# Value products of an attention layer: four heads in one entry instead of one, in a software-pipelined kernel

### Which function is being tuned?

```python
scores = jnp.einsum('bhqd,bhkd->bhqk', q, k) / jnp.sqrt(HD)
scores = scores + beta * adj_e
scores = jnp.where(adj_e > 0, scores, -9000000000000000.0)
probs = jax.nn.softmax(scores, axis=-1)
out = jnp.einsum('bhqk,bhkd->bhqd', probs, v)
```

### What was edited?

A V unit now stands for a chunk: it waits for the transposed probabilities of four heads and does their 16 products in one go, so a turn has three V units for twelve. The four transposed heads are kept at once: two in `prT` as before, two in the low halves of staging tiles 2 and 1, which the query and key projections use at the end of a turn. Waits are adapted: the copies of T units wait for the V unit of the chunk before, the copies into the two staging tiles also for the stores from them, and the projections' staging waits for the value products. The list of units is in another order throughout. Of it, the parts around the last two heads of a turn are shown.

```diff
+        prT_of = [prT[:, 0, :, :], prT[:, 1, :, :]] + [
+            stage[:, n, 1, :].bitcast(F32).rearrange("p (b n) -> p b n", b=GB) for n in (NT - 1, NT - 2)]
 ...
 # ScalarE, unit A
+                    if i in (NT - 2, NT - 1):
+                        if some(n := g * DC):
+                            eng.wait_ge(o_mm, n)
 ...
 # ScalarE, unit T
-                    if some(n := g * NQ + q - 1):
+                    if some(n := g * DC + q // HPC):
                         eng.wait_ge(o_mm, n)
-                    eng.activation(prT[:, q % 2, :, :], bank_t[:, :], ACT.Copy).then_inc(pt_sb, 1)
+                    if q in (2, 3):
+                        eng.wait_ge(st_qk[(NT - 1, NT - 2)[q - 2]], (g + 1) * (32 * 2))
+                    eng.activation(prT_of[q % HPC], bank_t[:, :].rearrange("p (b n) -> p b n", b=GB),
+                                   ACT.Copy).then_inc(pt_sb, 1)
 ...
 # TensorE, unit V
-                    q = u[1]
-                    c, j = divmod(q, HPC)
-                    eng.wait_ge(pt_sb, g * NQ + q + 1)
-                    if q == 0:
+                    c = u[1]
+                    eng.wait_ge(pt_sb, g * NQ + HPC * (c + 1))
+                    if c == 0:
                         eng.wait_ge(v_sb, (g + 1) * GB)
-                    if j == 0:
-                        if some(n := g * DC + c):
-                            eng.wait_ge(att_ok, n)
-                    for b in range(GB):
-                        last = eng.matmul(bank_o[b * HD:(b + 1) * HD, j * N:(j + 1) * N], v[:, b, q, :],
-                                          prT[:, q % 2, b, :], start=True, stop=True)
+                    if some(n := g * DC + c):
+                        eng.wait_ge(att_ok, n)
+                    for j in range(HPC):
+                        for b in range(GB):
+                            last = eng.matmul(bank_o[b * HD:(b + 1) * HD, j * N:(j + 1) * N], v[:, b, c * HPC + j, :],
+                                              prT_of[j][:, b, :], start=True, stop=True)
                     last.then_inc(o_mm, 1)
 ...
 # the list of units, from T9 to the transposes D
-        (0, ("T", 9)), (0, ("Q", 11)), (1, ("P", 0)), (-1, ("H", 1, 1)), (0, ("V", 8)), (0, ("T", 10)),
-        (-1, ("E", 1, 0)), (1, ("P", 1)), (0, ("V", 9)), (-1, ("H", 1, 2)), (-1, ("E", 1, 1)), (0, ("T", 11)),
-        (0, ("V", 10)), (0, ("V", 11)), (-1, ("H", 1, 3)), (1, ("P", 2)), (0, ("O", 2)), (-1, ("C", 1, 0)),
-        (0, ("X", 0)), (1, ("A", 0)), (-1, ("C", 1, 1)), (0, ("X", 1)), (-1, ("C", 1, 2)), (1, ("A", 1)),
-        (-1, ("C", 1, 3)), (0, ("D", 0)), (0, ("D", 1)), (0, ("D", 2)), (-1, ("F", 0)), (1, ("A", 2)),
+        (-1, ("M", 1, 1)), (0, ("O", 1)), (0, ("Q", 10)), (0, ("T", 9)), (-1, ("H", 1, 1)), (0, ("Q", 11)),
+        (1, ("Z", 0)), (0, ("T", 10)), (-1, ("H", 1, 2)), (1, ("P", 0)), (0, ("T", 11)), (-1, ("E", 1, 0)),
+        (-1, ("H", 1, 3)), (-1, ("E", 1, 1)), (1, ("P", 1)), (0, ("V", 2)), (1, ("P", 2)), (0, ("O", 2)),
+        (-1, ("C", 1, 0)), (0, ("X", 0)), (1, ("Z", 1)), (-1, ("C", 1, 1)), (1, ("A", 0)), (0, ("X", 1)),
+        (1, ("A", 1)), (-1, ("C", 1, 2)), (-1, ("C", 1, 3)), (0, ("D", 0)), (0, ("D", 1)), (0, ("D", 2)),
```

More of the change, by code:

```diff
@@ L527, in unit @@
                     eng.wait_ge(pt_mm, g * NQ + q + 1)
-                    if some(n := g * NQ + q - 1):
+                    if some(n := g * DC + q // HPC):
                         eng.wait_ge(o_mm, n)
-                    eng.activation(prT[:, q % 2, :, :], bank_t[:, :], ACT.Copy).then_inc(pt_sb, 1)
+                    if q in (2, 3):
+                        eng.wait_ge(st_qk[(NT - 1, NT - 2)[q - 2]], (g + 1) * (32 * 2))
+                    eng.activation(prT_of[q % HPC], bank_t[:, :].rearrange("p (b n) -> p b n", b=GB),
+                                   ACT.Copy).then_inc(pt_sb, 1)
                 elif u[0] == "O":
                     c = u[1]
-                    eng.wait_ge(o_mm, g * NQ + HPC * (c + 1))
+                    eng.wait_ge(o_mm, g * DC + c + 1)
                     if c == 0:
@@ L616, in unit @@
                     eng.wait_ge(v_mm, g * GB + b + 1)
-                    if some(n := g * NQ):
+                    if some(n := g * DC):
                         eng.wait_ge(o_mm, n)
```

### What does the profiler show before the change?

One profiled execution on the slowest core, in us unless ns is written; L12 is line 12 of the kernel. 1 busy time (PEld: TensorE's weight loads), 2 busy tenths in 40 slices (PEclk: granted clock), 3 DMA queues, 4 the chain that ended last, 5 costly groups with the idle time before them and its releaser, 6 DMA issues.

```text
span 1572.8 us, 30417 instructions
## 1 busy us (share of the span) xinstructions
PE 1493.4 (95%) x9376; PEld 1246.2 (79%) x9376; DVE 1175.6 (75%) x2476; ACT 777.6 (49%) x2401; POOL 291.1 (19%) x255
## 2 busy tenths in 40 slices
PE   5699999999999999999999999999999999999874
PEld 4478788888878888887888888788887878888663
DVE  4647877868687787878778787787878778787755
ACT  2626537273653737356273644628364472726421
POOL 1511212112121211212111121211112121111110
PEclk9699999999999999999999999999999999999987
DMA  9646462645736265473735547263564726456010
GB/s 328 227 161 228 148 240 98 231 152 173 259 134 234 88 228 184 151 269 117 246 103 213 200 147 264 103 237 134 197 219 147 247 108 224 141 187 227 28 61 20
DMA packets 119499, 279.30 MB, mean 178 GB/s; under 512 B 8880, under 2 KB 21168, under 8 KB 119472
## 3 DMA queue, kind: packets, MB, share of 16 engines
q1 hardware_dynamic: 119472, 278.96, 50.8%
HBM read 153.10 MB, written 125.83 MB: 177 GB/s over the span
## 4 chain that ended last, share of the span: by engine, by line
PE 85%; issue 6%; DVE 3%; ACT 2%; DMA 2%; POOL 1%; SPq 0%; ACTq 0%; DVEq 0%; POOLq 0%
PE bank_p L806 36%; PE bank_o L806 10%; PE bank_s L806 8%; PE bank_t L863 6%; PE bank_s L854 4%; PE bank_c L944 4%; PE bank_u L944 4%; PE bank_o L875 4%; PE bank_c L955 3%; PE bank_p L955 3%; PE bank_o L883 1%; ACT pr L579 1%; DMA qk<-qk_scr 1%; ACT prT L530 1%; DVE hl L683 1%
## 5 line engine op out<-in xcount | busy, mean ns | idle before, releaser
L522 ACT ACTIVATE pr<-pr,nmax 128x128 f32<-128x128 f32 x768 | 297.3, 393 | 99.2 <-DVE nmax L636 98.2
L631 DVE SCALAR_TENSOR_TENSOR pr<-bank_s,bias 128x512 f32<-128x512 f32 x192 | 132.1, 688 | 78.3 <-PE bank_t L863 59.1
L806 PE MATMUL bank_p<-hT_hi,w_hi 128*128 128x512 f32 x432 | 179.3, 415 | 5.3 <-POOL hT_lo L472 3.9
L806 PE MATMUL bank_p<-hT_hi,w_lo 128*128 128x512 f32 x432 | 172.7, 400 | 0.0
L806 PE MATMUL bank_p<-hT_lo,w_hi 128*128 128x512 f32 x432 | 172.4, 399 | 0.0
L554 ACT ACTIVATE nT_hi<-bank_p 128x512 fp32r<-128x512 f32 x144 | 85.4, 593 | 155.7 <-PE bank_p L806 155.7
L676 DVE TENSOR_TENSOR nT_lo<-bank_p,nT_hi 128x512 fp32r<-128x512 f32 x144 | 98.8, 686 | 83.2 <-ACT nT_hi L554 83.2
L449 POOL TENSOR_TENSOR xn<-xn,stage 128x512 f32<-128x512 f32 x48 | 61.6, 1283 | 536.4 <-DVE stage L645 536.4
L522 ACT ACTIVATION_READ_ACCUMULATOR pr<-pr,nmax 128x1 f32 x768 | 147.0, 191 | 0.0
L636 DVE TENSOR_REDUCE nmax<-pr 128x4 f32<-128x512 f32 x192 | 131.8, 686 | 6.6
L530 ACT ACTIVATE prT<-bank_t 128x512 f32<-128x512 f32 x192 | 113.4, 591 | 46.3 <-PE bank_t L863 44.2
(11 more groups left out here) (148 smaller groups left out, 3758.4 us busy)
## 6 DMA issues: line engine op xcount, KB each, us to landing
qk_scr<-stage SPq DMA_DIRECT2D x192, 512.0 KB, 3.6
qk<-qk_scr SPq DMA_DIRECT2D x192, 512.0 KB, 4.7
cs<-xT_in SPq DMA_DIRECT2D x16, 768.0 KB, 7.3
xn<-xn_in SPq DMA_DIRECT2D x16, 768.0 KB, 6.2
out_dram<-xn SPq DMA_DIRECT2D x16, 768.0 KB, 6.5
pr<-out_dram SPq DMA_DIRECT2D x16, 768.0 KB, 4.3
out_dram<-cs SPq DMA_DIRECT2D x16, 768.0 KB, 4.8
adj<-adj_in SPq DMA_DIRECT2D x16, 256.0 KB, 5.7
```

What stands on the lines that cost most here:

```text
L522: last = eng.activation(pr[:, q % 3, b, :], pr[:, q % 3, b, :], ACT.Exp, bias=nmax[:, q % 3, b:b + 1], accum_out=rsum[:, c, b, j:j + 1])
L631: eng.scalar_tensor_tensor(out=pr[:, q % 3, :, :], in0=bank_s[q % 2][:, :].rearrange("p (b n) -> p b n", b=GB), scalar=float(1.0 / np.sqrt ...
L806: last = eng.matmul(out, a(c), b(c), start=(c == 0 and n == 0), stop=(c == DC - 1 and n == 2))
```

### How fast was the old version?

| | before |
|---|---|
| median of 3 runs | 1575.15 us (1574.15 to 1575.37) |
| the profiled execution | 1574.53 us, its span 1572.8 us |
| TensorE matmul busy | 1493.4 us (95%), mean granted clock 0.979 |
| VectorE, ScalarE, GpSimd busy | 1175.6, 777.6, 291.1 us |
| stretch 700 to 797 us | TensorE 96.13 of 97.00 us busy, VectorE 74.78, ScalarE 52.35, granted clock 1.00 |
| TensorE idle before value products (line 875), whole span | 24.6 us in 94 places with nothing waited for ("issue"); 16.7 us in 34 places until ScalarE's copy to `prT` |

### What did the forecast say?

TensorE was taken to bound the turn: 2.5 us removed (2.2 us for stretches, plus the 0.33 us wait) less 0.8 us of new wait left about 1.7 us a turn, 27 us in 16 turns, so 1548 us, between 1531 and 1567 us.

### What happened to the run time?

Change in run time: -1.7%.

With the change the kernel takes 1549.26 us (median, 1548.48 to 1552.4) against 1575.26 us before; the ratio is 0.9831, 95% interval 0.9818 to 0.9844. That is 26.0 us less. The granted clock is 1.00 in the middle of both traces, so the difference is one of work and waits.

What follows compares the result with a forecast made beforehand.

Steps and rivals of the forecast that it cites:

- The mechanism: TensorE, busy 96.13 of 97.00 us, bounds the turn; the time follows what the change does to distances between its entries.
- The price of the stretches: TensorE's V units: eight stretches less a turn, each at 0.14 + 0.17 us, 2.5 us, taken as 2.2 us.
- eleven stretches: Stretches of value products in a turn before the change, two neighbours already joined; three after it.
- a cautious cut from 2.5 to 2.2 us: Stretches' saving lowered because some entries into value products are cheaper, since other units precede them.
- The wait for the last head's copy: Before the last head's products: 0.33 us a turn goes, since a projection now stands between its transpose and the products.
- The new wait before the transposes of O: Behind the third V unit, TensorE waits for ScalarE's copy of the bank: 1.18 less 0.36 us, so 0.8 us.
- the order for neutral: Residual and norm up to D keep the same work beside them; no new wait beyond the 0.8 us before O.

### Why was the prediction right, and where it was off?

The forecast was 1548 us; the kernel takes 1549.26 us. TensorE bounds nearly the whole turn (one pass of the loop, one group of four graphs) before and after, and the time moved by what its entries lie apart. The mechanism was right. That the number is so close is in part luck, since terms that were missing on both sides nearly cancelled.

**The main cause.** The value products (unit V) use the array in column parts of 128x32, all other matmuls the full 128x128. Each stretch of value products, a run of them with nothing else between, has a price of its own, for the way into column parts and back. Joining four heads brings ten stretches a turn down to three. With only the joining made, in the old order, the kernel took 1564.2 us, 11.3 us less than before, and its turn, waits taken out, was 1.67 us shorter: 0.24 us for each of seven stretches. With three stretches more in the changed kernel it took 1563.63 us against 1549.26 us, and with twelve single heads in the new order 1610.07 us. Those give 0.28 and 0.30 us a stretch, once the waits that these orders added or removed are reckoned. That it is the change of shape, and not the visit as such, was shown by taking the same products at full width in the kernel before, which then no longer computes the attention: the units around them became 1.21 us a turn shorter, and the step from a projection to a value product fell from 0.33 to the usual 0.23 us. A lone head's extra of 0.14 us inside the unit went too: two heads together took 1.78 us there, twice the 0.89 us of one. The Trainium skill says in "TensorEngine Tiling (Array Packing)", section Key Properties, that changing the tiling mode drains the engine; these distances agree with it.

**The price of the stretches, 2.2 us a turn forecast.** The mechanism was right; count and price were both too high. I counted eleven stretches before, where the trace has ten, and took 0.31 us for each, where the runs show 0.24 to 0.30; a cautious cut from 2.5 to 2.2 us made up for part of that. The seven stretches of the joining gave 1.67 us. The full change is worth 2.32 us a turn once its waits, told below, are set apart (1.84 + 0.79 + 0.34 + 0.20 - 0.53 - 0.32), so 0.65 us come with the new order. Between the timelines of the two kernels with joined units, about 0.3 us of it lie in cheaper ways in. Scores or a projection stand ahead of the value products in the new order. Transposes stood ahead of two of the three units in the old one, and they cost 0.2 us more there than before another unit, while scores cost at most 0.06 and a projection 0.12 us more. Another 0.14 us is a wait of the old order: the transposes of the fourth head come 1.62 us behind the unit in front of them instead of 1.48, since they wait for ScalarE's exponential. In the timeline of TensorE's weight loads of the kernel with the joining alone:

```profile
699.64 0.42 PEld L871 LDWEIGHTS bank_t<-ident,pr 128*128 128x128 f32 x4 [0.18 <-ACT pr L527]
```

The remaining 0.2 us are small differences at other places, and no run isolated any of these parts.

**The wait for the last head's copy, 0.33 us forecast.** Before the change the last head's products waited for ScalarE to copy their transposed operand. That wait is 0.53 us. The idle time that the profile writes beside an entry leaves out part of what the wait costs; the distance of starts holds all of it: 1.11 us for the last two heads where two joined ones take 0.58. Another 0.32 us was not in the sum: the transposes of the attention's output (unit O), then the first context product waiting 0.21 us for VectorE, took 0.81 us and now take 0.49.

**The new wait before the transposes of O, 0.8 us forecast.** It measured 0.79 us. But the prediction put it on TensorE's account alone, and I then expected other work to fill it, which was wrong. When TensorE did a context product in it, the kernel took 1548.74 us, the same: the transposes behind the norm (unit D) then waited for VectorE. The normalising of the residual begins 5.83 us behind the transposes of O in one kernel and 5.84 us in the other. There the turn is bound by the chain from the last value products through ScalarE, TensorE, GpSimd and VectorE, with TensorE's work just fitting beside it.

**Left out: the new order's own part.** The sum took the order for neutral beside its one new wait. The joining alone gives 11.3 of the 26.0 us, since in the old order the last V unit waits 1.31 us a turn for ScalarE's copy. Moving only that unit behind the next projection gave 1567.05 us and no gain. The wait turned into one for VectorE, whose weighting of the second layer's attention stood too late in the list: the projection lost 1.09 us. In the full change this weighting stands earlier, and the projection loses 0.34 us. Yet the new order with single heads was 34.6 us slower than before, of which 22.3 us are a wait that the places chosen for them made. So the order adds 14.9 us to what the joining gives, and without the joining it gave nothing in the one placement that ran. No single move was shown to hold the order's part.

Beside the 0.34 us of that projection, the order brings one more wait that the sum lacked, 0.20 us. It stands before the first projection N behind the transposes D. N needs the low parts of the transposed graphs, which VectorE makes by a subtraction (`hT_lo`). VectorE's timeline before, and after the change:

```profile
737.64 0.55 DVE L706 BATCH_NORM_STATS2 st<-cs 128x6 f32<-128x384 f32 x1
738.11 0.67 DVE L670 TENSOR_TENSOR hT_lo<-bank_t,hT_hi 128x512 fp32r<-128x512 f32 x1
...
725.98 1.02 DVE L713 BATCH_NORM_STATS2 st<-cs 128x6 f32<-128x384 f32 x2
726.91 0.69 DVE L677 TENSOR_TENSOR hT_lo<-bank_t,hT_hi 128x512 fp32r<-128x512 f32 x1
```

In both kernels N starts 0.13 us after the last of three such subtractions. The first of them begins 0.67 us behind the start of ScalarE's first copy in the kernel before (737.43) and 0.89 us behind it after the change (726.02). VectorE first finishes two of the second layer's statistics there, where it had one to finish before. By this count the wait is 0.22 us.

**The sum.** 1.7 us a turn in 16 turns were forecast, 27 us: 2.2 + 0.33 us removed, 0.8 us added. Found were 2.32 + 0.53 + 0.32 = 3.17 us removed and 0.79 + 0.34 + 0.20 = 1.33 us added, so 1.84 us a turn, 27.9 us from the first turn's D to the last one's, of which the start and the end of the kernel took 1.9 us back.

### What carries over to other kernels?

Where matmuls of a narrow array shape are sprinkled among full-width ones, count the stretches and not the instructions: here a stretch cost 0.24 to 0.30 us beside 0.22 us for each head in it, and idle staging tiles were enough to hold the operands until four were there. Read costs from start to start in the timeline, since busy times overlap and the noted idle time is less than what a wait costs. Before filling a wait with other work, measure the chain that runs beside it to the next meeting point: if it is of the same length, the wait only moves.

### What did the runs show of the hardware?

Four float32 value products, one for each graph, cost 0.22 us when they go into four column parts, and 0.89 us at full width, where two heads took 1.78 us: a factor of four. The way into column parts cost 0.09 to 0.10 us: the first product came 0.33 us instead of 0.23 us behind the last matmul of a projection, and 0.20 instead of 0.11 us behind that of a scores unit. I had expected a full-width product to cost what a transpose does, 0.36 us for four 128x128 blocks. It doesn't: a float32 transpose of that size took less than half of the time of a float32 product of the same size.
